# First expert layer: results weighted at their eviction and summed into the residual in device memory

## What was changed

The residual and the routing weights are written to device memory at the start. GpSimd gathers, for every tile, the weight of each of its rows, 4 bytes per row. VectorE multiplies a result by its weight while it copies it out of PSUM, and the scatter adds the row to the token's row of the residual in device memory. Each scatter waits until the one before has landed. At the end of the layer 1 MB of sums is read back over `acc` in four transfers, and VectorE's 32 weighted adds are gone. The weights of the second layer are loaded once the last tile's matmuls are done, no longer after the last add. In the second expert layer the gathers behind the first eight share semaphores in groups of five, not four.

```diff
     left = rest[taken:]
-    added = 0
-    for n, slot in enumerate(left):
+    for slot in left:
         items += slot
-        due = max(0, n - 12) * m.NT // (len(left) - 13)
-        items += [("add", t) for t in range(added, due)]
-        added = max(added, due)
     return items
...
+
+
+            m.y_dram = nc.dram_tensor(t + "y", [NTOK + P if m is m0 else m.K * NTOK + m.tiles * P, D], F32, kind="Internal").ap()
+            if m is m0:
+                m.w_dram = nc.dram_tensor(t + "w", [m.K * NTOK, 1], F32, kind="Internal").ap()
+                m.w_at = sb(t + "w_at", [P, m.tiles], U32)
+                m.w_row = sb(t + "w_row", [P, m.tiles])
+                m.weighed, m.w_stored, m.x_kept = sem(t + "weighed"), sem(t + "w_stored"), sem(t + "x_kept")
+                m.w_got = [sem(t + f"w_got{i}") for i in range(XBUF)]
...
+            def sums_back():
+
+                sp.wait_ge(m0.y_out[0], 16 * m0.tiles)
+                for i in range(NT // 2):
+                    sp.dma_start(acc[:, 2 * i:2 * i + 2, :],
+                                 m0.y_dram[2 * i * P:(2 * i + 2) * P, :].rearrange("(t p) c -> p t c", p=P)).then_inc(m0.back[i], 16)
...
+            sp.wait_ge(m0.weighed, 1)
+            sp.dma_start(m0.w_dram.rearrange("(t p k) o -> p t (k o)", p=P, k=m0.K), m0.weight[:, :, 0:m0.K]).then_inc(m0.w_stored, 16)
+            for b in range(NB):
+                sp.wait_ge(x_in[b], 16)
+            sp.dma_start(m0.y_dram[0:NTOK, :].rearrange("(t p) c -> p t c", p=P), acc[:]).then_inc(m0.x_kept, 16)
+            sp.dma_start(m0.y_dram[NTOK:NTOK + P, :], acc[:, 0, :]).then_inc(m0.x_kept, 16)
...
             other_experts(m0)
-            results_back(m0)
-
-            for t in range(NT):
-                wait_added(sp, m0, t)
+            sums_back()
+            sp.wait_ge(m0.y_ps, m0.tiles + 1)
...
+                def gather_weights(n):
+                    pool.indirect_dma_start(
+                        out=m.w_row[:, n:n + 1], out_offset=None, in_=m.w_dram,
+                        in_offset=bass.IndirectOffsetOnAxis(ap=m.w_at[:, n:n + 1], axis=0)).then_inc(m.w_got[n % XBUF], 16)
+
                 for n in range(ahead):
                     gather(n)
                 for t in range(m.tiles + lag):
                     if t + ahead < m.tiles:
                         gather(t + ahead)
+                    if t == 0:
+                        pool.wait_ge(m.ids_ready, 2)
+                        if m is m0:
+                            pool.wait_ge(m.w_stored, 16)
+                    if m is m0 and t < m.tiles:
+                        if t >= XBUF:
+                            pool.wait_ge(m.y_sb, t - XBUF + 1)
+                        gather_weights(t)
                     n = t - lag
-                    if n == 0:
-                        pool.wait_ge(m.ids_ready, 2)
-                    if n >= 0:
-                        pool.wait_ge(m.y_sb, n + 1)
-                        pool.indirect_dma_start(
-                            out=m.y_dram, out_offset=bass.IndirectOffsetOnAxis(ap=m.dest[:, n:n + 1], axis=0),
-                            in_=ysb[:, n % YBUF, :], in_offset=None).then_inc(m.y_out[n % YBUF], 16)
+                    if n < 0:
...
+                        continue
+                    pool.wait_ge(m.y_sb, n + 1)
+                    to = bass.IndirectOffsetOnAxis(ap=m.dest[:, n:n + 1], axis=0)
+                    if m is m0:
+                        if n == 0:
+                            pool.wait_ge(m.x_kept, 32)
+                        else:
+                            pool.wait_ge(m.y_out[0], 16 * n)
+                        pool.indirect_dma_start(out=m.y_dram, out_offset=to, in_=ysb[:, n % YBUF, :], in_offset=None,
+                                                compute_op=ALU.add).then_inc(m.y_out[0], 16)
+                    else:
+                        pool.indirect_dma_start(out=m.y_dram, out_offset=to, in_=ysb[:, n % YBUF, :], in_offset=None
+                                                ).then_inc(m.y_out[n % YBUF], 16)
...
             def add_attention(i):
 
-                for t in (2 * i, 2 * i + 1):
-                    wait_added(dve, m0, t)
+                dve.wait_ge(m0.back[i], 16)
                 dve.wait_ge(wo_ps, i + 1)
                 nc.vector.tensor_tensor(acc[:, 2 * i:2 * i + 2, :], ps[:, 4 + i, :].rearrange("p (t c) -> p t c", t=2),
...
+                if m is m0:
+                    dve.sem_inc(m.weighed, 1)
...
+                if m is m0:
+
+                    nc.vector.tensor_scalar(m.w_at[:], m.spare[:, 2, :], -1.0, 0.0, ALU.add, ALU.max)
+                    nc.vector.scalar_tensor_tensor(out=m.dest[:], in0=m.ids[:].bitcast(I32), scalar=1.0, in1=m.spare[:, 1, :],
+                                                   op0=ALU.mult, op1=ALU.add).then_inc(m.ids_ready, 1)
+                else:
+                    nc.vector.scalar_tensor_tensor(out=m.dest[:], in0=m.spare[:, 2, :], scalar=-1.0, in1=m.spare[:, 1, :],
+                                                   op0=ALU.add, op1=ALU.add).then_inc(m.ids_ready, 1)
...
                 elif kind == "down":
                     t, = which
                     dve.wait_ge(m.y_ps, t + 2)
-                    at_least(dve, m.y_out[t % YBUF], 16 * (t // YBUF))
-                    nc.vector.tensor_copy(ysb[:, t % YBUF, :], ps[:, 6, 0:D]).then_inc(m.y_sb, 1)
+                    at_least(dve, m.y_out[0], 16 * (t - YBUF + 1))
+                    dve.wait_ge(m.w_got[t % XBUF], 16 * (t // XBUF + 1))
+                    nc.vector.tensor_scalar(ysb[:, t % YBUF, :], ps[:, 6, 0:D], m.w_row[:, t:t + 1], None, ALU.mult).then_inc(m.y_sb, 1)
...
-                elif kind == "add":
-                    combine(m, which[0])
-
-            for b in range(YBUF):
-                dve.wait_ge(m0.y_out[b], 16 * len(range(b, m0.tiles, YBUF)))
+
+            dve.wait_ge(m0.y_out[0], 16 * m0.tiles)
```

More of the change, by code:

```diff
@@ L67, in landing @@
         return t, 16
-    four = (t - EARLY) // 4
-    return EARLY + four, 16 * min(4, m.tiles - EARLY - 4 * four)
+    five = (t - EARLY) // 5
+    return EARLY + five, 16 * min(5, m.tiles - EARLY - 5 * five)
 def at_least(eng, sem, value):
@@ L306, in build @@
             m.x_dram = nc.dram_tensor(t + "x", [NTOK, D], F32, kind="Internal").ap()
[L307 to L311, removed]
+            m.y_dram = nc.dram_tensor(t + "y", [NTOK + P if m is m0 else m.K * NTOK + m.tiles * P, D], F32, kind="Internal").ap()
[5 more added lines that the diff above has]
+                m.w_got = [sem(t + f"w_got{i}") for i in range(XBUF)]
+            if m is m1:
+                m.z = pT[:].rearrange("p a j n -> p (a j n)")[:, 0:NT * m.K * D].rearrange("p (t k c) -> p t k c", t=NT, k=m.K)
             m.w_loaded = sem(t + "w_loaded")
@@ L325, in build @@
             if m is m1:
-                m.early_in = [sem(f"early_in{i}") for i in range(EARLY + -(-(m1.tiles - EARLY) // 4))]
+                m.early_in = [sem(f"early_in{i}") for i in range(EARLY + -(-(m1.tiles - EARLY) // 5))]
             if m is m0:
@@ L340, in build @@
             m.y_sb = sem(t + "y_sb")
-            m.y_out = [sem(t + f"y_out{i}") for i in range(YBUF)]
-            m.back = [sem(t + f"back{i}") for i in range(NT)]
-            m.added = sem(t + "added")
+            m.y_out = [sem(t + f"y_out{i}") for i in range(1 if m is m0 else YBUF)]
+            m.back = [sem(t + f"back{i}") for i in range(NT // 2 if m is m0 else NT)]
+            if m is m1:
+                m.added = sem(t + "added")
         x_in = [sem(f"x_in{i}") for i in range(NB)]
@@ L427, in results_back @@
                 for t in range(NT):
-                    if t >= m.zbuf:
-                        wait_added(sp, m, t - m.zbuf)
-                    sp.dma_start(m.z[:, t % m.zbuf], rows_of[t]).then_inc(m.back[t], 16)
+                    sp.dma_start(m.z[:, t], rows_of[t]).then_inc(m.back[t], 16)
             def other_experts(m):
@@ L509, in _ @@
             for m in (m0, m1):
-                pool.iota(m.spare[:, 0, :], [[P, m.tiles]], base=m.K * NTOK + 1, channel_multiplier=1,
+                pool.iota(m.spare[:, 0, :], [[P if m is m1 else 0, m.tiles]], base=m.K * NTOK + 1 if m is m1 else NTOK,
+                          channel_multiplier=1,
                           allow_small_or_imprecise_dtypes=True).then_inc(const, 1)
@@ L904, in integer_ids @@
                                                     op0=ALU.mult, op1=ALU.add))
-                nc.vector.scalar_tensor_tensor(out=m.dest[:], in0=m.spare[:, 2, :], scalar=-1.0, in1=m.spare[:, 1, :],
-                                               op0=ALU.add, op1=ALU.add).then_inc(m.ids_ready, 1)
+                if m is m0:
[5 more added lines that the diff above has]
+                                                   op0=ALU.add, op1=ALU.add).then_inc(m.ids_ready, 1)
             def light_tiles(m):
@@ L930, in combine @@
                     at_least(dve, m.added, n)
```

(2 more changed lines are left out.)

## The program it belongs to

```python
def _L0_ffn_ref(x, W_up, W_gate, W_down, gate_inp):     # 1024 tokens, C 256, H 448, E 16, K 4
    xf = x.reshape(b * t, c)
    logits = xf @ gate_inp.T
    topv, topi = jax.lax.top_k(logits, K)
    w = jax.nn.softmax(topv.astype(jnp.float32), axis=-1).astype(x.dtype)
    dense_w = jnp.zeros((n, E), x.dtype).at[jnp.arange(n)[:, None], topi].set(w)
    u = jnp.einsum('nc,ehc->neh', xf, W_up)
    g = jnp.einsum('nc,ehc->neh', xf, W_gate)
    h = jax.nn.silu(g) * u
    y = jnp.einsum('neh,ech,ne->nc', h, W_down, dense_w)
    return y.reshape(b, t, c)
...
xn = _layernorm(x, axis=-1)
x = x + _L0_attn_ref(xn, ...) + _L0_ffn_ref(xn, ...)     # softmax attention, 16 heads of 16
xn = _layernorm(x, axis=-1)
x = x + _L1_attn_ref(xn, ...) + _L1_ffn_ref(xn, ...)     # linear attention; 8 experts, 2 per token, and a shared one
```

## Where the time went without the edit

| | |
|---|---|
| time, median of 3 runs | 547.21 us (545.53 to 549.23) |
| profiled execution | 549.06 us, span 547.3 us |
| TensorE busy | 474.2 us (87%) |
| VectorE busy | 295.4 us (54%) |
| GpSimd busy | 154.3 us (28%) |
| mean granted TensorE clock | 0.94 |
| weighted adds of the first layer (L931) | x32, 396.4 us to 414.1 us |
| scatter of a tile (L563) | x47 |
| reads of the results back | x8, 512 KB each, 3.8 us to landing |

### Profiler output for the unedited kernel

One profiled execution on the slowest core, in us unless ns is written; L12 is line 12 of the kernel. 1 busy time (PEld: TensorE's weight loads), 2 busy tenths in 40 slices (PEclk: granted clock), 3 DMA queues, 4 the chain that ended last, 5 costly groups with the idle time before them and its releaser, 6 DMA issues.

```text
span 547.3 us, 7884 instructions
## 1 busy us (share of the span) xinstructions
PE 474.2 (87%) x2275; PEld 314.2 (57%) x2275; DVE 295.4 (54%) x892; ACT 185.1 (34%) x425; POOL 154.3 (28%) x165
## 2 busy tenths in 40 slices
PE   0693699999999999999999999999866999789960
PEld 0351366666666666666666666666445445768840
DVE  9688145444445455545545455433399555725535
ACT  4541122223334334334333343343530461114420
POOL 9102133232232223232323222121100002764550
PEclk9997699999999999999999999999857899899985
DMA  6469935244441444143143111100535400441226
GB/s 208 150 172 177 224 123 197 66 142 143 139 140 45 137 140 140 35 146 123 49 140 131 45 37 40 30 22 20 198 131 179 158 0 20 105 97 58 86 80 230
DMA packets 24630, 61.61 MB, mean 113 GB/s; under 512 B 5216, under 2 KB 11744, under 8 KB 24544
## 3 DMA queue, kind: packets, MB, share of 16 engines
q1 hardware_dynamic: 17392, 42.50, 25.2%
q0 software_dynamic: 6720, 18.36, 11.2%
q10 hardware_dynamic: 480, 0.26, 0.2%
HBM read 43.93 MB, written 12.45 MB: 103 GB/s over the span
## 4 chain that ended last, share of the span: by engine, by line
PE 78%; DVE 15%; issue 3%; DMA 2%; ACT 1%; POOL 0%; DVEq 0%; POOLq 0%; SPq 0%; ACTq 0%
PE ps L1272 26%; PE ps L1292 15%; DVE acc L931 4%; PE ps L1283 4%; PE ps L1345 4%; PE ps L1155 4%; PE ps L1312 4%; PE ps L1333 3%; PE ps L1398 3%; PE ps L1259 2%; PE ps L1169 2%; PE ps L1444 1%; PE ps L1102 1%; PE ps L1390 1%; DVE rstd L773 1%
## 5 line engine op out<-in xcount | busy, mean ns | idle before, releaser
L1272 PE MATMUL ps<-m0wug,xgT 128*128 x376 | 160.7, 550 | 0.7 <-ACT xgT L593 0.7
L980 DVE CUSTOM_DVE_ANT_0 xT<-ps,mask_qk 128x128 f32<-128x128 f32 (+3 forms) x128 | 62.3, 486 | 87.4 <-PE ps L1312 87.3
L563 POOL DMA_INDIRECT m0y<-vf,m0dest x47 | 49.4, 1051 | 183.3 <-DVE vf L973 183.3
L697 ACT ACTIVATE pT<-ps 128x512 f32<-128x512 f32 (+3 forms) x128 | 56.0, 442 | 122.2 <-PE ps L1333 122.1
L1292 PE MATMUL ps<-m0wd,hT 112*128 x376 | 90.1, 382 | 0.0
L1272 PEld LDWEIGHTS ps<-m0wug,xgT 128*128 128x128 f32 x376 | 66.4, 193 | 40.3 <-issue 39.6
L1292 PEld LDWEIGHTS ps<-m0wd,hT 112*128 112x128 f32 x376 | 68.9, 190 | 13.5 <-issue 5.1
L549 POOL DMA_INDIRECT xg<-m0x,m0ids x47 | 45.7, 972 | 92.9 <-PE ps L1259 59.0
L675 ACT COPY hT<-ps 112x512 f32<-112x512 f32 x47 | 27.5, 586 | 51.6 <-PE ps L1283 51.0
L549 POOL DMA_INDIRECT later<-m1x,m1ids x23 | 21.9, 951 | 80.6 <-DVE m1ids L899 73.9
L973 DVE COPY vf<-ps 128x256 f32<-128x256 f32 x47 | 20.0, 425 | 44.3 <-PE ps L1292 44.3
(11 more groups left out here) (246 smaller groups left out, 657.1 us busy)
## 6 DMA issues: line engine op xcount, KB each, us to landing
m0wug<-in_wug SPq DMA_DIRECT2D x16, 896.0 KB, 4.9
m0wd<-in_wd SPq DMA_DIRECT2D x16, 448.0 KB, 6.1
m0wug<-m0y SPq DMA_DIRECT2D x8, 512.0 KB, 3.8
qa<-q_parts SPq DMA_DIRECT2D x24, 128.0 KB, 2.3
m0wug<-in_wug SPq DMA_DIRECT2D x1, 2048.0 KB, 9.6
pT<-m1y SPq DMA_DIRECT2D x8, 256.0 KB, 4.5
acc<-in_x SPq DMA_DIRECT2D x2, 512.0 KB, 4.2
m0x<-xn SPq DMA_DIRECT2D x1, 1024.0 KB, 5.6
```

Of the source, the lines that this page charges most:

```text
L563: pool.indirect_dma_start(out=m.y_dram, out_offset=bass.IndirectOffsetOnAxis(ap=m.dest[:, n:n + 1], axis=0), in_=ysb[:, n % YBUF, :], in_o ...
L697: nc.scalar.activation(pT[:, kb % 2, j, kb * P:S], ps[:, 1 + n % 2, kb * P:S], ACT.Exp).then_inc(p_sb, 1)
L980: nc.vector.tensor_tensor_reduce(xT[:, 0, 0:L], ps[:, 0, 0:L], mask_qk[:, S - L:S], 1.0, NEG, ALU.add, ALU.max, rowmax[:, g, i:i + 1]).the ...
L1272: last = mm_(ps[:, bank, 0:m.H], xgT[:, t % 2, c, :], m.wug[:, bass.ds(slot, 1), c, part, :].rearrange("p a n -> p (a n)"), start=c == 0, ...
```

## On the chip

The kernel now needs 0.85% less time.

The changed kernel takes 542.90 us (median of 10 runs, 540.41 to 545.06), the kernel before 548.64 us beside it; the ratio is 0.9915, 95% interval 0.9894 to 0.9936. That is 0.85% or 4.7 us faster. The two medians differ by more, 5.7 us (their ratio is 0.9895, at the edge of the interval); this text goes by the measured ratio and its interval. A second measurement on another chip gave 0.9913 (0.9889 to 0.9937). The profiled execution took 542.92 us, its span 541.2 us.

The account below looks back on a forecast made before the run. The prediction took TensorE to bound the kernel through the first expert layer, with the tile stage unchanged. Its sum was 547.2 - 2.0 (end of layer) + 0.5 (start) = 545.7 us, range 543.2 to 548.8.

Parts of the forecast that it names:

- The tile stage keeps its length: First expert layer's tiles: chained accumulating scatters and one small gather per tile fit the 6.78 us spacing, so nothing waits longer.
- The way to slower: Accumulating scatters landing after over 6.78 us; at 8 us the chain adds 56 us, about 603 us; slower by over 1%: 0.13.
- Most of the 15.5 us isn't won: End of first expert layer: under VectorE's 32 adds, TensorE's chain ends at 418.07 us, 2.1 us before the statistics.
- Gain at the end 2.0 us: End of first expert layer: TensorE's chain starts about 1.4 us sooner, statistics end about 418.1 in place of 420.1 us.
- the output projection's duration: TensorE at the layer's end: 9.64 us in the kernel before, ending at 418.07; without adds the chain ends near 416.6.
- Cost at the start 0.5 us: Kernel start: writing 1.1 MB of residual and the weights while first gathers wait for busy DMA engines costs 0.5 us.

## Looking back

### Why the prediction was right in direction and short in size

**Main cause.** The change is 4.7 us faster (by the ratio of 0.9915) chiefly because VectorE's 32 weighted adds, 15.5 us at the end of the first expert layer, are gone. With 32 equal adds put back into the changed kernel the ratio to the kernel before went from 0.9915 to 1.002 (1.0004 to 1.0036), 547.07 us against 546.31. With the adds alone taken out of the kernel before, and all 4 MB still read back, it was 0.9942 (0.9922 to 0.9962), which is 3.2 us. The smaller traffic is not needed for the gain at the end: from the last attention group's transposes to the next layer's, the trace has 22.3 us before, 18.0 in the changed kernel and 18.0 with the adds taken out and the reads kept. The earlier loading of the second layer's weights and the semaphores in groups of five were not tried alone; both were in the kernel with the adds put back, which had no gain left.

**The tile stage keeps its length: right.** It was argued that one more small gather per tile and a chain of accumulating scatters fit into the 6.78 us between two tiles. A scatter landed after 3.9 us, and from the first to the last eviction it took 312.4 us against 312.2. The way to slower, a scatter of over 6.78 us at every tile, did not come: the longest of the 47 landed after 7.2 us. The Trainium skill, page "DMA: Bandwidth & Descriptors", section "Rules for kernel authors", asks that an accumulating DMA wait for the earlier one on the same bytes; no run here took that wait away, and the trace shows that it cost the tiles nothing, six of 47 scatters waiting for it, 16.4 us of GpSimd in all.

**Most of the 15.5 us isn't won: right.** TensorE's own chain, from attention's last group through 16 transposes to the output projection, lay just beneath the adds. It begins about 1.4 us sooner (its wait fell from 2.39 to 1.00 us), as forecast, and now it sets the end: VectorE waits 0.25 us for TensorE ahead of the last add. (The prediction has the last weighted add ending at 414.1 us; that is its start, and it ends at 414.6. No term of the sum hangs on it.)

**Gain at the end 2.0 us: mis-sized.** The step that failed is the output projection's duration, carried over from the kernel before as 9.64 us. It took 7.17 us, 2.5 us less, and that is more than the 2.0 us of the whole term. The granted clock was 0.50 until about 413.5 us before, 9.4 us after the 16 transposes began; in the changed kernel it was 1.00 from about 404.4 us, 4.1 us after. With the earlier start and the faster projection the last statistics follow TensorE at once, and the stretch shrinks by 4.3 us, not by 2.0. The measure of the change is the ratio of the runs, 4.7 us, and not the 6.1 us between the two profiled spans (547.3 and 541.2).

**Ahead of the adds: not in the sum, and open.** Of those 6.1 us, 1.2 lie before the first eviction and 1.3 between the last eviction and the last group's transposes (15.1 us before, 13.8 after), where the granted clock was 0.50 from about 389.8 to 393.0 us before and stayed at 1.00 after; behind the stretch 0.5 us are lost. These differences recur. The three traces of kernels with plain scatters, the adds taken out in one of them, have the first eviction at 73.3 to 73.6 us and that fall of the clock; the five with accumulating scatters have the first eviction at 70.3 to 72.2 us and no such fall. They may be part of the change's gain that isn't the adds, or the luck of executions: the one with the adds taken out was the slowest of its kernel's six (545.11 us), the one with the early writes the third slowest of twelve (549.19 us). No run separates the two.

**The delay costs more than itself: shown, its rule not.** Three adds, 1.53 us, ahead of the last group's normalisation in the changed kernel took the ratio to 1.0005, and the stretch to 21.8 us, the projection again taking 9.54 us. The delay alone would be 0.3%; the difference of the ratios is 0.9%. In all three traces without delay or adds the projection took 7.17 us, in all five with either 9.5 to 9.65 us. It was not TensorE's idleness ahead of the transposes: with 1.5 us of spare transposes in the delay the wait was 1.16 us, and the projection still took 9.57 us. The Trainium skill, page "TensorE: Matmul & The Clock Gate", section "Part 1: The HAM clock gate", says that the moment at which the clock rises varies by 500 ns to either side from run to run. The three early rises agree among themselves (3.8 to 4.1 us after the transposes began). The five late ones, 9.1 to 9.4 us after, lie some 5 us behind them, so by the measurement the moment moves by far more here. What goes with the two cases is the distance from the clock's last fall: the transposes began 6.2 to 6.4 us after it where the rise came early, 7.7 to 8.0 us after it where it came late. The filled delay moved that distance from 6.2 to 7.8 us while the wait ahead of the transposes stayed near 1 us, and the rise came late. It also added work on both engines, and no run moved the fall alone, so the distance isn't shown as the cause.

How often each case comes outside the traces read here stays open. The mean granted clock was 0.952 or more in 11 of the changed kernel's 16 runs and in 5 of 24 with the delay, filled or not, and these runs were the faster ones (542.1 against 544.2 us, 544.2 against 546.9 us). That fits an early rise in some of the runs of each, but the mean takes in every stage of the kernel.

**Cost at the start 0.5 us: not contradicted.** The early writes of the residual and the weights alone gave 1.0011 (0.9992 to 1.0031). Expecting from the two traces that they would gain 1.2 us was wrong: the first eviction came at 73.6 us with the writes, at 73.3 without. In the changed kernel's two traces it came sooner (72.1 and 72.2 us), which the writes don't explain. Left open is why the adds are worth 3.2 us out of the kernel before and 1.002 - 0.9915, some 5.7 us, out of the changed one. The interval of each ratio is about 1 us wide to either side, which may cover part of this.

In sum, 545.7 us was forecast and 542.9 measured, just under the range's low end of 543.2. The chance of 0.77 on a change within 1% held, and the forecast gain of 1.5 us was a third of the 4.7 (the two medians, 548.64 and 542.90 us, differ by 5.7).

### What to carry to other kernels

Before pricing work taken off one engine, follow the chain of the other engine just beneath it: that chain keeps most of the time, here all but 4.7 of 15.5 us. If the granted clock in that stretch is low, its durations aren't constants: give the sum twice, once with the rows at the low clock and once with the same instructions at the high one, and let the range hold both. Here a scatter that adds in device memory cost the tiles nothing, landing after 3.9 us with 6.78 us between two tiles.

### What the runs showed of the hardware that was not expected

The accumulating indirect scatter of 128 rows of 1 KB occupied GpSimd for 1.62 us and landed after 3.9 us; the plain one 0.98 and 2.5 us. The gather of 128 weights of 4 bytes cost almost what the gather of 128 rows of 1 KB does: 0.96 us of GpSimd against 0.98.

The same 32 matmuls took 7.17 us in three traces and 9.5 to 9.65 us in five, by the moment at which the granted clock rose, and 1.5 us of delay ahead of them brought the longer time even where spare transposes filled the delay. The longer time came with transposes that began 7.7 to 8.0 us after the clock's last fall, the shorter with 6.2 to 6.4 us.
